# Four score banks, double exponentials and projections put singly between half turns, in the last 14 turns of the attention's second pass

**Profile.** The page is one execution under the profiler, slowest core; times in us unless marked ns, Lnnn a source line. Parts: engine busy times, 40 slices in busy tenths (PEclk is TensorE's granted clock), DMA queues, the critical chain, the costliest instruction groups (busy, mean ns, idle before and its releaser), DMA issues.

```text
span 821.1 us, 17852 instructions
## 1 busy us (share of the span) xinstructions
PE 804.5 (98%) x7076; PEld 278.8 (34%) x7076; DVE 750.8 (91%) x913; ACT 685.0 (83%) x1258; POOL 188.4 (23%) x197
## 2 busy tenths in 40 slices
PE   8999999999999999999999999999999999999998
PEld 6553442222222222222222222222222223365565
DVE  7959989999999999999999999999999974699986
ACT  3764369999999999999999999999999988867762
POOL 3655540000000010011001000100110011297676
PEclk9999999999999999999999999999999999999999
DMA  4264231212221241313123130403232021111000
GB/s 145 55 146 105 56 76 26 51 25 54 53 65 38 43 100 23 69 43 75 26 54 85 31 76 18 102 2 76 53 65 43 12 75 32 43 39 52 26 26 27
DMA packets 38028, 45.43 MB, mean 55 GB/s; under 512 B 14580, under 2 KB 27124, under 8 KB 36408
## 3 DMA queue, kind: packets, MB, share of 16 engines
q1 hardware_dynamic: 36792, 42.25, 22.4%
q10 hardware_dynamic: 1152, 2.04, 0.8%
HBM read 26.15 MB, written 13.63 MB: 48 GB/s over the span
## 4 chain that ended last, share of the span: by engine, by line
PE 74%; DVE 17%; ACT 4%; POOL 2%; issue 1%; DMA 1%; POOLq 0%; SPq 0%; DVEq 0%; ACTq 0%
PE ps L1408 29%; PE ps L1391 26%; DVE negmax L1036 12%; PE ps L1236 7%; PE ps L1368 4%; PE ps L1248 3%; POOL arena L668 1%; PE ps L1508 1%; ACT probs L902 1%; POOL arena L728 1%; DVE probs L982 1%; PE ps L1333 1%; DVE stats L967 1%; PE ps L1225 1%; PE ps L1478 1%
## 5 line engine op out<-in xcount | busy, mean ns | idle before, releaser
L1036 DVE TENSOR_REDUCE negmax<-ps 128x1 f32<-128x1024 f32 x512 | 585.3, 1212 | 26.8 <-PE ps L1368 26.7
L902 ACT ACTIVATE probs<-ps 128x512 f32<-128x512 f32 x1024 | 548.9, 596 | 33.4 <-PE ps L1391 12.3
L1408 PE MATMUL ps<-probs,v_st 128*32 128x256 f32 x4096 | 327.0, 391 | 3.9 <-ACT probs L902 3.7
L1391 PE MATMUL ps<-qb,kb 50*128 50x512 bf16 x1024 | 311.8, 381 | 0.2
L1368 PE MATMUL ps<-ka,qa 48*128 48x512 bf16 x980 | 301.0, 381 | 0.4
L1408 PEld LDWEIGHTS ps<-probs,v_st 128*32 128x32 f32 x4096 | 80.7, 108 | 216.3 <-ACT probs L902 203.4
L1391 PEld LDWEIGHTS ps<-qb,kb 50*128 50x128 bf16 x1024 | 64.8, 93 | 213.5 <-ACT probs L902 192.0
L379 POOL CAST nm_parts<-nm_turned 128x32 bf16<-128x32 f32 x30 | 6.9, 228 | 474.6 <-DVE nm_turned L1045 474.6
L1236 PE MATMUL ps<-xnT,wT 128*128 128x512 f32 x192 | 93.5, 613 | 1.6 <-ACT arena L812 0.9
L1368 PEld LDWEIGHTS ps<-ka,qa 48*128 48x128 bf16 x980 | 58.9, 93 | 23.8 <-issue 16.3
L1236 PEld LDWEIGHTS ps<-xnT,wT 128*128 128x128 f32 x192 | 32.8, 189 | 43.9 <-issue 25.8
(11 more groups left out here) (113 smaller groups left out, 488.2 us busy)
## 6 DMA issues: line engine op xcount, KB each, us to landing
qa<-q_near SPq DMA_DIRECT2D x16, 256.0 KB, 4.1
qb<-q_near SPq DMA_DIRECT2D x16, 256.0 KB, 4.3
v_st<-arena SPq DMA_DIRECT2D x16, 256.0 KB, 4.0
qb<-nm_parts SPq DMA_DIRECT2D x256, 1.0 KB, 1.7
c_scr<-ctx_raw SPq DMA_DIRECT2D x16, 256.0 KB, 2.0
xres<-_attn_hidden_states_dram SPq DMA_DIRECT2D x8, 256.0 KB, 8.2
qa<-q_far SPq DMA_DIRECT2D x16, 128.0 KB, 4.2
qb<-q_far SPq DMA_DIRECT2D x16, 128.0 KB, 4.4
```

The source lines that it names most:

```text
L902: nc.scalar.activation(probs[:, g % 2, k, :], ps[:, b_bank(g, k), :], ACT.Exp).then_inc(exp_done, 1)
L1036: nc.vector.tensor_reduce(negmax[:, par, h // (HPG // 2), h % (HPG // 2), tt:tt + 1], ps[:, lo:hi + 1, :], AX.XY, ALU.max, negate=True).th ...
L1391: nc.tensor.matmul(ps[:, b_bank(g, k), :], kb[rows, par, kt * P:(kt + 1) * P], qb[rows, par, 4 * slot + k, :], start=True, stop=True).then ...
L1408: last = nc.tensor.matmul(ps[32 * q:32 * q + 32, ctx_bank[u], cols], v_st[:, par, kt, slot, :], probs[:, g % 2, q, cols], start=(u_g == 0 ...
```

**Old kernel.**

| what | before |
|---|---|
| time, median of 3 | 822.96 us (822.64 to 822.96) |
| the profiled execution's own time | 822.88 us |
| span of the profile, first to last instruction | 821.1 us |
| TensorE busy | 804.5 us, 98% |
| VectorE busy | 750.8 us, 91% |
| ScalarE busy | 685.0 us, 83% |
| GpSimd busy | 188.4 us, 23% |
| granted TensorE clock, mean | 1.000 |

**Task.**

```python
xn = _layernorm(x)
# layer 0 attention: 16 heads of 8 channels, one k and one v for all
scores = einsum('bthd,bsd->bhts', q, k)
probs = softmax(scores, axis=-1)
ctx = einsum('bhts,bsd->bthd', probs, v).reshape(bsz, tgt_len, 128)
x = x + (ctx @ Wo.T + bo) + ffn0(xn)
xn = _layernorm(x)
# layer 1: q, k softmaxed over pairs of channels, cumulative sums over positions
kv = cumsum(einsum('zsD,zsd->zsDd', k, v), axis=1);  kn = cumsum(k, axis=1)
out = einsum('zsD,zsDd->zsd', q, kv) / sum(q * kn)
x = x + (out @ Wo1.T + bo1) + ffn1(xn)
```

**Patch.** In the last pair's turns 18 to 31 the four scores take banks 4 to 7, and ScalarE takes one exponential over two banks, so two instructions a turn instead of four. Projections and transposes are issued as "drain pieces" of one or two tiles, one after each of a turn's two halves of products: batch 0's eight projection tiles in turns 18 and 19, batch 1's eight in turns 20 to 23, the eight transposes in turns 24 and 25. The context has two buffers, batches going to them by turns, with a semaphore each. Some projections and transposes write other banks, and VectorE copies batch 0's transposes after batch 1's statistics instead of before.

```diff
-        cn = qa[:].rearrange("p s h t -> p (s h t)").bitcast(F32)[:, 0:T]
-        xn1 = qa[:].rearrange("p s h t -> p (s h t)").bitcast(F32)[:, T:2 * T].rearrange("p (n d) -> p n d", d=D)
+        qa_words = qa[:].rearrange("p s h t -> p (s h t)").bitcast(F32)
+        cn = [qa_words[:, T * n:T * n + T] for n in range(2)]
+        xn1 = qa_words[:, 2 * T:3 * T].rearrange("p (n d) -> p n d", d=D)
...
         def turn_bank(b, n):
 
-            return 3 if n == 0 else DEN_BANK if b == 1 else 2
+            return ((2, 1), (3, DEN_BANK), (3, 2), (3, 2))[b][n]
+
+        def proj_bank(b, n):
+
+            return ((3, 2), (1, 3), (3, 3), (3, 3))[b][n]
+
+        def in_drain(i, g):
+
+            return is_last_pair(i) and g >= DRAIN_AT
...
-        def b_bank(g, k):
-
-            return 5 + (4 * g + k) % 3
+        def b_bank(i, g, k):
+
+            return DRAIN_BANK + k if in_drain(i, g) else 5 + (4 * g + k) % 3
...
                 sp.wait_ge(ctx_n_stored, 16 * min(2 * b + 2, PAIRS))
-                wait(sp, proj_done, 2 * b)
-                sp.dma_start(cn, src).then_inc(cn_loaded, 16)
+                wait(sp, proj_done, 2 * (b - 1))
+                sp.dma_start(cn[b % 2], src).then_inc(cn_loaded[b % 2], 16)
...
+                    if in_drain(i, g):
+                        for k in (0, 2):
+                            bank = b_bank(i, g, k)
+                            act.wait_ge(b_scores, 4 * n + k + 2)
+                            nc.scalar.activation(probs[:, g % 2, k:k + 2, :], ps[:, bank:bank + 2, :],
+                                                 ACT.Exp).then_inc(exp_done, 2)
+                        continue
...
             first_input(0)
-            first_copies()
             for n in range(2):
                 add_proj(1, n)
                 tile_sums(1, n)
             statistics(1)
+            first_copies()
             normalise(1)
...
+            def project_ctx(b, n, tiles=range(TPC)):
+
+                for t in tiles:
+                    if t == 0:
+                        pe.wait_ge(wf_loaded[1], 16)
+                        pe.wait_ge(cn_loaded[b % 2], 16 * (b // 2 + 1))
+                        pe.wait_ge(max_taken, ALL_A)
+                        if (b, n) == (1, 1):
+                            pe.wait_ge(proj_added, 1)
+                        elif b > 1:
+                            pe.wait_ge((xnT1_ready, proj_added)[n], 2 * b + n)
+                    last = nc.tensor.matmul(ps[:, proj_bank(b, n), t * D:(t + 1) * D],
+                                            cn[b % 2][:, n * CH + t * P:n * CH + (t + 1) * P], wT[:, W_O0, :],
                                             start=True, stop=True)
...
+            def drain_piece(q):
+
+                for m in (2 * q, 2 * q + 1):
+                    if m < 2 * TPC:
+                        project_ctx(0, m // TPC, [m % TPC])
+                if 0 <= q - TPC < 2 * TPC:
+                    project_ctx(1, (q - TPC) // TPC, [(q - TPC) % TPC])
+                for m in (2 * (q - 3 * TPC), 2 * (q - 3 * TPC) + 1):
+                    if 0 <= m < 2 * TPC:
+                        turn_xn1(0, m // TPC, [m % TPC])
...
                 j = 4 * g + k
-                if j != 2:
+                if in_drain(i, g):
+                    used = [m for m in range(4) if b_bank(i, g - 1, m) == b_bank(i, g, k)]
+                    if used:
+                        pe.wait_ge(exp_done, 4 * (n - 1) + used[-1] + 1)
+                    else:
+                        pe.wait_ge(max_taken, ALL_A)
+                elif j != 2:
                     wait(pe, exp_done, 4 * n + k - (1 if j < 2 else 2))
...
+                    if in_drain(i, g):
+                        drain_piece(2 * (g - DRAIN_AT))
                     for k in range(2):
                         b_score(i, g, 2 + k)
...
-                    for b in range(2):
-                        at = PROJECT_AT[b]
-                        if is_last_pair(i) and g in (at, at + 1):
-                            project_ctx(b, g - at)
-                    if is_last_pair(i) and g == TURN_AT:
-                        for n in range(2):
-                            turn_xn1(0, n)
+                    if in_drain(i, g):
+                        drain_piece(2 * (g - DRAIN_AT) + 1)
...
-PROJECT_AT, TURN_AT = (19, 27), 25
+DRAIN_AT, DRAIN_BANK = 18, 4
```

More of the change, by code:

```diff
@@ L248, in build @@
         x_added = [sem(f"x_added{n}") for n in range(2)]
-        cn_loaded = sem("cn_loaded")
+        cn_loaded = [sem(f"cn_loaded{n}") for n in range(2)]
         proj_done = sem("proj_done")
@@ L901, in exps @@
                         act.wait_ge(b_scores, 4 * n + k + 1)
-                        nc.scalar.activation(probs[:, g % 2, k, :], ps[:, b_bank(g, k), :],
+                        nc.scalar.activation(probs[:, g % 2, k, :], ps[:, b_bank(i, g, k), :],
                                              ACT.Exp).then_inc(exp_done, 1)
@@ L1097, in add_proj @@
                 nc.vector.tensor_tensor(x1[:, TPC * n:TPC * n + TPC, :], xres[:, ds(bt * b + TPC * n, TPC), :],
-                                        ps[:, 3, :].rearrange("p (n d) -> p n d", d=D),
+                                        ps[:, proj_bank(b, n), :].rearrange("p (n d) -> p n d", d=D),
                                         ALU.add).then_inc(proj_added, 1)
@@ L1321, in _ @@
             gates0(SPLIT_FROM)
[L1323 to L1334, removed]
-                                            start=True, stop=True)
-                last.then_inc(proj_done, 1)
@@ L1338, in turn_xn1 @@
[L1338 to L1345, removed]
-                    last = turn(ps[:, turn_bank(b, n), t * P:(t + 1) * P], xn1[:, n * TPC + t, :])
-                last.then_inc(x1_turned, 1)
+            def project_ctx(b, n, tiles=range(TPC)):
[10 more added lines that the diff above has]
+                                            cn[b % 2][:, n * CH + t * P:n * CH + (t + 1) * P], wT[:, W_O0, :],
+                                            start=True, stop=True)
+                    if t == TPC - 1:
+                        last.then_inc(proj_done, 1)
@@ new lines, in turn_xn1 @@
+            def turn_xn1(b, n, tiles=range(TPC)):
+                for t in tiles:
+                    if t == 0:
+                        pe.wait_ge(xn1_ready, bt * b + TPC * (n + 1))
+                        if n == 0:
+                            pe.wait_ge(proj_added, 2 * b + 2)
+                        elif b == 0:
+                            pe.wait_ge(proj_added, 3)
+                        elif b > 1:
+                            pe.wait_ge(kv_ready, 4 * b)
+                    last = turn(ps[:, turn_bank(b, n), t * P:(t + 1) * P], xn1[:, n * TPC + t, :])
+                    if t == TPC - 1:
+                        last.then_inc(x1_turned, 1)
@@ L1388, in b_score @@
                 j = 4 * g + k
-                if j != 2:
+                if in_drain(i, g):
[5 more added lines that the diff above has]
+                elif j != 2:
                     wait(pe, exp_done, 4 * n + k - (1 if j < 2 else 2))
-                nc.tensor.matmul(ps[:, b_bank(g, k), :], kb[rows, par, kt * P:(kt + 1) * P],
+                nc.tensor.matmul(ps[:, b_bank(i, g, k), :], kb[rows, par, kt * P:(kt + 1) * P],
                                  qb[rows, par, 4 * slot + k, :], start=True, stop=True
```

**Effect.** The kernel now needs 3.6% more time.

The kernel takes 852.0 us (851.55 to 853.61, four runs), against 822.8 us before in the same comparison: ratio 1.0359, 95% interval 1.0345 to 1.0373. It is slower by about 29 us. The profiled execution is the slowest of the four, 853.61 us, with a span of 851.7 us, so lengths read from its trace are those of that one.

A forecast was written before the change was run, and what follows sets the result against it. The prediction took TensorE to bound the turns and added 2.1 us of stop, 0.5 of edges and 0.3 of later exponentials: 2.9 us, from 822.96 to 825.9 us, 8 times in 10 between 822.6 and 827.8 us.

The forecast's parts named there:

- TensorE, not ScalarE, sets the turns; cheaper exponentials and a fourth bank bring nothing: In the last pair's turns, TensorE takes 2.20 us a turn while ScalarE idles 1.17 us, so relieving ScalarE gains nothing.
- The second batch's context comes late, and TensorE stops in turn 20: Turn 20's first tile is due at 677.37 us; its context, asked for at 676.10, lands 3.4 us later, at 679.50.
- TensorE stops for about 2.1 us, and every later turn moves back by it: From turn 20 on, the wait for the second batch's context delays all later turns and the pass's end by 2.1 us.
- Sixteen places for one or two tiles instead of five blocks cost 0.5 us at their edges: In the projections and transposes, each slot costs some 0.05 us at its edges, less the five: 0.5 us, an estimate.
- The exponential over two banks ends later, 0.3 us: In the six plain turns at the end, a double exponential near 0.9 us, not 0.6, may cost 0.05 us each.

**Why the prediction was wrong.**

The main cause of the outcome: TensorE stands idle in turn 20 for the second batch's context (4.33 us in the execution that was profiled, the slowest of four); in that stop its granted clock falls from 1.00 to 0.50 (2.4 to 1.2 GHz), and the single tiles that follow, spread among scores and products, don't bring it back for 58 us. The 29.0 us divide, by times of runs, into 22.7 us that go when the idle time is filled with matmuls (852.0 to 829.3 us, clock 1.000), 3.4 us for the filled stop itself (829.3 to 825.85 us, where the load was asked for earlier and nothing stopped), and 2.9 us for the new order at full clock (825.85 to 822.95 us).

- **TensorE, not ScalarE, sets the turns; cheaper exponentials and a fourth bank bring nothing.** Right in what it denies. With four banks and double exponentials alone the kernel took 824.28 us instead of 822.95, and no turn came below 2.20 us. It holds for the turns of before only: with double exponentials ScalarE is on the chain in the turns that have no tiles.
- **The second batch's context comes late, and TensorE stops in turn 20.** Right in mechanism and place; put at 2.1 us, it measured 4.33. SyncE came free at 677.4 and not at 676.1 us (its eight small loads ran from 670.9 to 676.8 instead of from 669.9 to 674.8), and the load took 4.7 us and not 3.4, beside the store ahead of it and the third batch's 512 KB right behind it. The late SyncE is not the rule: with the same order of issues it was free at 675.8 and 676.0 us in two other traces. The long load doesn't: in one of them, where batch 1's tiles went in blocks of four, it took 4.9 us, for a stop of 3.22 us. That these transfers slowed each other fits but was not tried alone.
- **"TensorE stops for about 2.1 us, and every later turn moves back by it."** This is the step that failed. It priced a stop at its own length, with every turn behind it at the old 2.20 us. The clock fell to 0.50 in the stop, and the turns behind took 3.94 us each without tiles (1.97 us for a half), as scores went from 0.60 to 1.03 us and products from 0.64 to 1.08 us. Nothing in the rows that I read spoke of the clock, as it was 1.00 in the whole trace before; the largest idle time of TensorE that I had seen near the place was 0.67 us, and I never asked what one several times as long does. (The same trace has one of 1.55 us ahead of a matmul at 742.2 us, in the second layer, at a clock of 1.00 throughout.)
- **Sixteen places for one or two tiles instead of five blocks cost 0.5 us at their edges.** They measured 2.0 us at full clock: one tile costs 0.42 us, two 0.64 and four in a block 1.09.
- **The exponential over two banks ends later, 0.3 us.** It measured 0.8 us in the six plain turns at the end: one instruction lasts 1.02 us, and the chain products, scores, exponential, products then takes 2.34 us a turn.

With the load asked for earlier, and so without the stop, the changed kernel took 825.85 us. That this is next to my 825.9 us is chance, as my sum had 2.1 us of stop in it and too little of all else.

My first theory after the result had a false half as well, that one stop is enough to lose the clock to the pass's end. The stop put alone into the kernel before, with its projections in blocks of four tiles, lost the clock for 14 us only and cost 9.3 us. The same with single tiles took 848.9 us, and the changed kernel with blocks in the place of single tiles 831.2 us instead of 852.0. So the blocks against single tiles decide how long the clock stays down, and the banks and exponentials don't. The runs with the stop alone, with the stop and single tiles, with blocks and with the filled stop are single runs, but their differences of 16 to 23 us are far above the spread of under 2.1 us of the changed kernel's four, whose mean granted clocks, 0.965 to 0.968, show that it lost the clock for about as long each time. The length of the stop varied among the traces (3.2 to 6.1 us), which accounts for some microseconds and not for these, and it doesn't order them: 5.03 us with blocks cost 14 us of lower clock, 4.33 us with single tiles 58.

The Trainium skill, "TensorE: Matmul & The Clock Gate", section "What's actually happening", says that the array's clock is gated by how busy TensorE has recently been, half speed being the resting state. The traces agree on the fall, in each of the four runs in which TensorE stood 3.2 to 6.1 us. On the return this case has a stretch of 54 us in which the profile calls TensorE busy for 53.84, all of it at 0.50.

**What to carry to other kernels.**

Before a load is moved, or its first use is moved ahead, line up its earliest landing with the use: here one issue moved ahead of eight small transfers was worth 26 us. Where TensorE's clock is at 1.00, price a stop of several microseconds with the clock in it, at the pace measured at half clock for all matmuls behind it (here 3.94 us for a turn of 2.20, 1.8 times), and ask what work follows: here the clock came back behind projections in blocks of four tiles, and the same tiles strewn singly did not bring it back. Where a wait can't be avoided, matmuls whose results nobody reads can fill it: here that was worth 22.7 us. On an engine that is busy throughout there is no slack to fill, and cutting blocks into single tiles adds their edges (0.42 us for one against 0.27 us for each of four).

**What the runs showed of the hardware.**

- The granted clock fell inside stops of TensorE of 4.33, 5.03 and 6.05 us, and 0.8 us after the end of one of 3.22 us. It did not in or behind stops of 0.67 and 1.55 us, nor where 3.68 us of matmuls filled the stop.
- At 0.50 the profile shows TensorE busy for 53.84 of 54 us (684 to 738 us). The busy share alone hides a clock that is halved; durations of one and the same matmul and the clock's row show it.
- It came back 0.4 us after the end of the second of two blocks of four tiles in one run and 1.8 us after it in another; where single tiles and attention turns ran, it stayed away for 48 and 58 us. In the run with 48 us a block of eight transposes (1.91 us) did not bring it back, and it was back 2.0 us after the first block of four tiles. What of a block counts was not tried.
- An exponential over two banks lasts 1.02 us and one over a single bank 0.60 us. Back to back the gain is next to nothing: two double ones took 2.11 us and four single ones 2.13 us. And the double one hands both banks over only at its end.
